# Counting comparisons with wider matmuls, and subtracting gelu rows in pairs

### What does this kernel compute?

```python
def balanced_assignment(scores):
    taken = jnp.zeros((T,), dtype=bool)
    for e in range(E):
        s = jnp.where(taken, -jnp.inf, scores[:, e])
        _, idx = jax.lax.top_k(s, C)
        parts.append(idx)
        taken = taken.at[idx].set(True)
    return jnp.concatenate(parts)
...
T, E, C = 8192, 8, 1024
routed = feat[sort_by_expert].reshape(E, C, D)          # D = 256
h = layer_norm(routed, ln_g, ln_b)
h = gelu(einsum('ecd,edf->ecf', h, w1) + b1[:, None, :])   # F = 1024
h = einsum('ecf,efd->ecd', h, w2) + b2[:, None, :]
out = routed + h
```

### What was edited?

The per-partition sum on DVE goes. PE multiplies the ones matrix with the comparison bits themselves, the two halves of the 64 columns added in PSUM, so that 7 x 32 sums come out; DVE then sums each group of 32 out of PSUM before it takes the digit. The counts, ranks and lists get other columns of bank 7. The subtraction for `hlo` is done for two chunks at a time, with four `hf` buffers in place of two, and `down` waits for the pair.

```diff
-        cnt = sb("cnt", [P, 7], BF16)
+        cnt = sb("cnt", [P, 7])
-        hf = sb("hf", [P, 2, MT])
+        hf = sb("hf", [P, 4, MT])
+        HALF = NT // 2
+        RANKS = 16
+        COUNTS = 512 - 7 * HALF
...
-                wait_after(ac, S.hlo_ready, g - 1)
-                ac.activation(hf[:, f % 2, :], banks[f % 2][:, :], ACT.Gelu_apprx_tanh, bias=b1s[:, e % 2, f:f + 1]
+                wait_after(ac, S.hlo_ready, g // 2 - 1)
+                ac.activation(hf[:, f % 4, :], banks[f % 2][:, :], ACT.Gelu_apprx_tanh, bias=b1s[:, e % 2, f:f + 1]
...
-                ac.activation(hhi[:, f, :], hf[:, f % 2, :], ACT.Copy).then_inc(S.hhi_ready, 1)
+                ac.activation(hhi[:, f, :], hf[:, f % 4, :], ACT.Copy).then_inc(S.hhi_ready, 1)
... count_above
-                ve.wait_ge(S.above_ready, STEPS * q + v + 1)
-                with nc.allow_low_precision(reason="counts up to NT are exact in bfloat16"):
-                    ve.tensor_reduce(cnt[:, 0:n], above[:, 0:n, :], AX.X, ALU.add).then_inc(S.cnt_ready, 1)
... take_digit
+                n = 3 if v == 0 else 7
                 ve.wait_ge(S.cnt_psum, STEPS * q + v + 1)
+                ve.tensor_reduce(cnt[:, 0:n], banks[7][:, COUNTS:COUNTS + n * HALF].rearrange("p (n t) -> p n t", t=HALF),
+                                 AX.X, ALU.add).then_inc(S.cnt_summed, 1)
+                ve.wait_ge(S.cnt_summed, STEPS * q + v + 1)
...
-                    ve.tensor_scalar(flag[:, :], banks[7][:, 0:7], C - 0.5, None, ALU.is_ge, ALU.add,
+                    ve.tensor_scalar(flag[:, :], cnt[:, :], C - 0.5, None, ALU.is_ge, ALU.add,
... low_h
+                if f % 2 == 0:
+                    return
                 ve.wait_ge(S.hhi_ready, FC * (2 * e + kb) + f + 1)
-                ve.tensor_tensor(hlo[:, f, :], hf[:, f % 2, :], hhi[:, f, :], ALU.subtract).then_inc(S.hlo_ready, 1)
+                a, b = slice(f - 1, f + 1), slice((f - 1) % 4, (f - 1) % 4 + 2)
+                ve.tensor_tensor(hlo[:, a, :], hf[:, b, :], hhi[:, a, :], ALU.subtract).then_inc(S.hlo_ready, 1)
... count_round
-                pe.wait_ge(S.cnt_ready, STEPS * q + v + 1)
+                pe.wait_ge(S.above_ready, STEPS * q + v + 1)
-                mm(banks[7][:, 0:n], ones16[:, :], cnt[:, 0:n], start=True, stop=True).then_inc(S.cnt_psum, 1)
+                for h in range(2):
+                    x = mm(banks[7][:, COUNTS:COUNTS + n * HALF], ones16[:, :], above[:, 0:n, h * HALF:(h + 1) * HALF],
+                           start=(h == 0), stop=(h == 1))
+                x.then_inc(S.cnt_psum, 1)
... down
-                pe.wait_ge(S.hlo_ready, FC * k + f + 1)
+                pe.wait_ge(S.hlo_ready, (FC * k + f) // 2 + 1)
```

More of the change, by code:

```diff
@@ L222, in tower @@
             score_step scores_saved pool_go dve_go pe_go
-            cand_ready above_ready cnt_ready cnt_psum flag_ready inc_ready thr_ready thr_first
+            cand_ready above_ready cnt_summed cnt_psum flag_ready inc_ready thr_ready thr_first
             masked_ready gteq_ready rank_psum place_steps place_of_ready taken_ready onehot_ready list_psum listf_ready list_ready
@@ L686, in take_list @@
                 wait_after(ac, S.list_ready, q)
-                ac.activation(listf[:, :], banks[7][:, 64:64 + 2 * CT_], ACT.Copy).then_inc(S.listf_ready, 1)
+                ac.activation(listf[:, :], banks[7][:, 0:2 * CT_], ACT.Copy).then_inc(S.listf_ready, 1)
             def round_b2(e):
@@ L1113, in take_digit @@
                     return
+                n = 3 if v == 0 else 7
                 ve.wait_ge(S.cnt_psum, STEPS * q + v + 1)
+                ve.tensor_reduce(cnt[:, 0:n], banks[7][:, COUNTS:COUNTS + n * HALF].rearrange("p (n t) -> p n t", t=HALF),
+                                 AX.X, ALU.add).then_inc(S.cnt_summed, 1)
+                ve.wait_ge(S.cnt_summed, STEPS * q + v + 1)
                 if v == 0:
-                    ve.tensor_scalar(inc[:, :].bitcast(I32), banks[7][:, 0:3], C - 0.5, -1.0, ALU.is_ge, ALU.mult
+                    ve.tensor_scalar(inc[:, :].bitcast(I32), cnt[:, 0:3], C - 0.5, -1.0, ALU.is_ge, ALU.mult
                                      ).then_inc(S.thr_first, 1)
@@ L1154, in place_tokens @@
                 ve.wait_ge(S.place_of_ready, 1)
-                rk = banks[7][:, 128:128 + 4 * NT].rearrange("p (a g n) -> p a g n", a=2, g=2)
+                rk = banks[7][:, RANKS:RANKS + 4 * NT].rearrange("p (a g n) -> p a g n", a=2, g=2)
                 for g in range(2):
@@ L1539, in rank_round @@
                 g = gteq[:, :, :].rearrange("p g n -> p (g n)")
-                mm(banks[7][:, 128:128 + 2 * NT], later16[:, :], g, start=True, stop=True)
-                mm(banks[7][:, 128 + 2 * NT:128 + 4 * NT], ones16[:, :], g, start=True, stop=True
+                mm(banks[7][:, RANKS:RANKS + 2 * NT], later16[:, :], g, start=True, stop=True)
+                mm(banks[7][:, RANKS + 2 * NT:RANKS + 4 * NT], ones16[:, :], g, start=True, stop=True
                    ).then_inc(S.rank_psum, 1)
@@ L1549, in list_piece @@
                 for j in range(i * JS, (i + 1) * JS):
-                    x = mm(banks[7][:, 64:64 + 2 * CT_], onehot[:, j // GROUP, :, j % GROUP], tokhot[:, j, :],
+                    x = mm(banks[7][:, 0:2 * CT_], onehot[:, j // GROUP, :, j % GROUP], tokhot[:, j, :],
                            start=(j == 0), stop=(j == NT - 1))
```

### What does the profiler show before the change?

How to read it: one execution, slowest core, us unless ns; L and a number is a source line. 1 busy time by engine, 2 the same in 40 slices (tenths; PEclk the granted TensorE clock), 3 DMA queues, 4 the chain that set the end, 5 groups by cost and what they waited for, 6 DMA issues and landing times.

```text
span 870.2 us, 15042 instructions
## 1 busy us (share of the span) xinstructions
PE 776.0 (89%) x4837; PEld 663.3 (76%) x4837; DVE 721.0 (83%) x1634; ACT 602.8 (69%) x1240; POOL 345.7 (40%) x460
## 2 busy tenths in 40 slices
PE   6999999999999999521499999999999999899996
PEld 5878888888888887410288888878888888798996
DVE  5589999999999999968889898998989989548441
ACT  2589898899889998410475856757667576685772
POOL 5234666665555547420404304334043240432421
PEclk9999999999999999865599999999999999999999
DMA  7311222222222211010403304123041140411210
GB/s 192 118 41 33 57 58 60 63 59 64 65 60 57 58 41 51 24 49 1 152 1 97 100 1 159 43 79 116 9 159 44 24 159 20 159 43 31 63 37 25
DMA packets 33807, 58.11 MB, mean 67 GB/s; under 512 B 5614, under 2 KB 25538, under 8 KB 33730
## 3 DMA queue, kind: packets, MB, share of 16 engines
q0 software_dynamic: 9216, 28.06, 12.0%
q1 hardware_dynamic: 23554, 28.47, 10.0%
q10 hardware_dynamic: 960, 0.63, 0.2%
HBM read 40.23 MB, written 16.91 MB: 66 GB/s over the span
## 4 chain that ended last, share of the span: by engine, by line
PE 27%; DVE 16%; issue 6%; DMA 5%; POOL 2%; ACT 2%; POOLq 0%; DVEq 0%; ACTq 0%
PE bank L1583 13%; PE bank L1600 12%; DMA hrow<-h_rows,lists 5%; DVE onehot L1200 4%; DVE hlo L1248 2%; POOL hrow L492 1%; DVE above L1104 1%; PE bank L1416 1%; DVE xhat L1256 1%; DVE cnt L1108 1%; DVE nlo L1244 1%; DVE lohot L1185 1%; DVE tokhot L1190 1%; ACT nbT L716 1%; PE bank L1598 1%
## 5 line engine op out<-in xcount | busy, mean ns | idle before, releaser
L492 POOL DMA_INDIRECT hrow<-h_rows,lists x64 | 71.2, 1112 | 241.9 <-DVE lists L1211 222.3
L1600 PE MATMUL bank<-w2hi,hhi 128*128 128x256 f32 x512 | 148.5, 290 | 0.0
L1600 PE MATMUL bank<-w2lo,hhi 128*128 128x256 f32 x512 | 144.6, 282 | 0.0
L1600 PE MATMUL bank<-w2hi,hlo 128*128 128x256 f32 x512 | 144.5, 282 | 0.0
L735 ACT ACTIVATE hf<-bank,b1s 128x512 f32<-128x512 f32 x128 | 87.3, 682 | 79.6 <-DVE hlo L1248 38.4
L1248 DVE TENSOR_TENSOR hlo<-hf,hhi 128x512 fp32r<-128x512 f32 x128 | 87.6, 688 | 53.6 <-ACT hhi L742 52.8
L499 POOL DMA_INDIRECT out_rows<-xhat,lists x64 | 66.7, 1042 | 108.5 <-DVE xhat L1256 93.0
L1410 PE MATMUL bank<-proj,eT 128*128 128x265 f32 (+1 forms) x384 | 99.3, 395 | 1.5 <-DVE r L972 1.5
L1600 PEld LDWEIGHTS bank<-w2hi,hhi 128*128 128x128 f32 x512 | 97.6, 191 | 1.7
L1600 PEld LDWEIGHTS bank<-w2lo,hhi 128*128 128x128 f32 x512 | 97.8, 191 | 1.2
L1600 PEld LDWEIGHTS bank<-w2hi,hlo 128*128 128x128 f32 x512 | 97.5, 190 | 0.0
(11 more groups left out here) (209 smaller groups left out, 1914.3 us busy)
## 6 DMA issues: line engine op xcount, KB each, us to landing
h_rows<-hrow SPq DMA_DIRECT2D x16, 520.0 KB, 3.4
w1s<-in_w SPq DMA_DIRECT2D x8, 1024.0 KB, 5.0
w2s<-in_w SPq DMA_DIRECT2D x8, 1024.0 KB, 8.9
erow<-in_table,row_of POOLq DMA_INDIRECT x64, 3.7
b2s<-in_b SPq DMA_DIRECT2D x8, 128.0 KB, 3.3
hrow<-h_rows,lists POOLq DMA_INDIRECT x64, 3.1
out_rows<-xhat,lists POOLq DMA_INDIRECT x64, 2.7
work<-in_proj ACTq DMA_DIRECT2D x1, 340.0 KB, 3.9
```

What stands on the lines that cost most here:

```text
L492: pl.indirect_dma_start(grow[:, kb, s, :], None, h1_rows, which).then_inc(g_rows[kb][s], 16)
L1600: x = mm(banks[2 + s][:, 0:D], h[:, f, a], w[:, f, :], start=False, stop=(f == FC - 1 and n == 2))
```

### How fast was the old version?

| | |
|---|---|
| time, median of 3 runs | 870.32 us (869.97 to 872.02) |
| profiled execution, time / span | 871.94 us / 870.2 us |
| busy share PE / DVE / ACT / POOL | 89% / 83% / 69% / 40% |
| chain that ended last | PE 27%, DVE 16%, issue 6%, DMA 5% |
| `hlo` subtraction, 128 x 512 (DVE) | x128, 688 ns |
| `w1lo` subtraction, 128 x 1,024 (DVE) | 1,215 ns |
| 398 to 420 us (search for expert 0) | PE busy 3.48, DVE 19.67 of 22 us; granted clock 0.50 |
| 467 to 518 us (an expert) | PE busy 49.44, DVE 46.27 of 51 us; granted clock 1.00 |
| 497 to 548 us | PE busy 48.33, DVE 45.60 of 51 us; granted clock 0.97 |

### What was expected?

From about 445 us on PE was taken to bound the kernel, with DVE nearly as full. The terms 8.5 - 6.5 + 1.5 - 0.5 gave +3 us: 873.3 us, range 866 to 879.

### Did it help?

The edit cost 2.8% of the run time.

The changed kernel takes 894.54 us (median of 3, 894.21 to 897.48) against 870.32 us: a ratio of 1.0281, 95% interval 1.0255 to 1.0307, 24.2 us slower. The profiled execution has a span of 892.5 us.

The account below looks back on a forecast made before the run.

Parts of the forecast that it names:

- the likeliest case: Whole kernel: slower, chance 0.43, against 0.32 for within 0.3% and 0.25 for faster.
- The paired subtraction: On DVE: one subtraction of about 1.22 us in place of 2 x 0.69, freeing another 1.3 us per expert.
- The wide counting matmuls: On PE under the experts' matmuls: two wide for one narrow, 0.17 us more per step, 50 steps, about 8.5 us.
- the lone search for expert 0: Search that stands alone: two wide matmuls lengthen each step, about 1.5 us more over ten steps.
- the search for expert 1: Half-hidden search: returns 0.5 us of what the search for expert 0 loses.
- The time given back: PE's waits under the experts' matmuls: shorter because DVE is freed and PE arrives later, about 6.5 us returned.
- VectorE's own savings: Per expert on DVE: sums from 0.62 to about 0.39 us free 2.3 us, paired subtraction another 1.3 us.
- the waits for the gathered rows: On PE, 6.0 us in all: should mostly go, as the row list is written about a microsecond sooner.
- The forecast's way to a faster kernel: Freed DVE and ACT time removes most one-hot waits, clock stays 1.00, about 1.5 us per expert: 864 us; faster 0.25.
- waits for one-hot rows: On PE, 6.4 us: mostly stay, as DVE keeps its work between ranks and one-hots.

### Why was the prediction wrong?

The direction was right: slower was the likeliest case, at 0.43. The size was not: +3 us were forecast and +24.2 measured, outside the range up to 879 us. Even the direction came mainly from something else than the cost that was forecast: with the wide counting matmuls and the short sum alone the kernel took 877.3 us against 870.8, 6.6 us more.

**The main cause, which no term of the sum held.** The paired subtraction was priced by its busy time on VectorE, as a gain, and its place in VectorE's order was not looked at. In the change the pair stands where its second chunk stood, and in the first block of six of the eight experts that place is behind the digit of search step 6. That digit needs a count that TensorE makes directly ahead of the matmuls that need the pair. So TensorE, which bounds this stretch, waited for a chain of sum, digit and pair: 2.33 us per expert, 14.0 us in 6 waits. Of the 22.3 us that the profiled span grew, TensorE's waits make 14.1 (31.1 us against 17.0) and its busy time 8.2 (423.3 us against 415.1, from 430 us on). With the pair put ahead of that digit, and all else of the change kept, the kernel took 879.4 us, 15.1 us less. With the kernel before changed only in that each first chunk, still subtracted singly, stood behind that digit, it took 879.4 us in place of 870.8, with 8.4 us of the same waits. With the pairs and the four gelu buffers alone, the sum left on VectorE, it took 888.5 us, with 11.8 us of them. VectorE took the instructions in the order in which they were written: in the trace the pair, whose inputs were ready at 611.52 us, began at 614.12, behind the digit, though VectorE stood idle for 1.13 us in between. The Trainium skill says so of this engine (TensorE: Matmul & The Clock Gate, section "Architectural detail: the array is 16× 32×32, not 1× 128×128": ScalarE and VectorE are strict first-in, first-out), and the trace agrees, with those two times.

**The wide counting matmuls: right in kind, too dear in size.** 0.17 us more per step was forecast, 8.5 us in all. The trace has 0.10: among `down` matmuls, 0.12 us apart, the stretch from the matmul before the count to the second one behind it was 0.36 us with the narrow matmul and 0.46 with the two wide ones. The narrow one thus already cost 0.12 (0.36 less two distances of 0.12), where the forecast had 0.07, and the wide pair 0.22. Fifty steps make 5 us, an estimate from these distances. The counting part alone, on the kernel before, cost 6.6 us, where about 1.3 us more are the lone search for expert 0: its step went from 2.42 to 2.55 us, ten times. For that search 1.5 us were forecast, so this term came out, though the first row list came only 0.3 us later in the changed kernel, where the search had begun 0.5 us sooner (at 376.57 in place of 377.07 us); the 0.5 us to be regained in the search for expert 1 was not measured by itself.

**The time given back: forecast 6.5 us, measured none.** VectorE's own savings came as priced (the sum 0.39 us, the pair 1.22 us), and the row list was written sooner behind its last matmul, 1.37 us in place of 2.35 in the two experts compared. But the waits for the gathered rows went only from 6.0 to 5.3 us in the changed kernel, and all of TensorE's waits without the 14.0 us were 17.1 us against 17.0. From the list to the first matmul on the gathered rows there were 14.0 to 14.2 us before and 14.0 after, and in one of the two experts TensorE also came sooner to that place, as a wait of 0.94 us for gelu was gone. With the counting alone TensorE's waits were 16.8 us, with the whole change and the pair ahead of the digit 17.9. VectorE mostly follows counts here that TensorE makes at fixed places: its idle time ahead of them rose from 2.5 to 40.9 us in the changed kernel, while it was busy 22 us less.

**The rest adds up.** 15.1 us for the order and 6.6 us for the counting leave about 2.5 us of the 24.2 for the paired subtraction in a better place; the two kernels that differ by it took 879.4 and 877.3 us, and 2.4 us of short waits for pairs remain. The two halves of the change cost 17.7 us (pairs) and 6.6 us (counting) when each was made alone, 24.3 together; that this meets the 24.2 is partly luck, as the pairs alone also lost time to a lower granted clock, 0.944 in the mean of the span, that the whole change did not have. The forecast's way to a faster kernel, with the 6.4 us of waits for one-hot rows gone and a clock of 1.00 that saves 1.5 us per expert, did not come: those waits fell to 5.1 us, and the mean granted clock of the span was 0.953 before and 0.956 after. Nor do its terms give the 864 us named: for six experts they make 15.4 us off 873.3, so 858.

### What carries over to other kernels?

When instructions are merged on an engine that works in order, the merged one can start only when the inputs of the last of them are there, and is easily left in that one's place: list what stands between the first one's old place and the new one, and ask of each whether it waits for the engine that waits for the result. Look for the waits of the bounding engine that a saving on another engine will shorten; here 22 us less on VectorE bought nothing, and one new wait of 2.33 us on TensorE in six experts cost 15 us. Before giving up such a merge, try moving it ahead of the waiting instruction: that one exchange of lines returned most of the loss, though it did not make the change worth having.

### What did the runs show of the hardware that was not expected?

Behind three of the six waits of 2.33 us TensorE also ran slower for a while. The windows of the kernel after, behind the wait that ends at 615.41 us, and of the kernel with the pair ahead of the digit, each from the first `down` matmul of the block to the next count (us; busy us and count of PE, PEld, DVE, ACT, POOL; granted clock, DMA share, GB/s):

```profile
615.41:620.34 4.93, 4.93 (x29) 4.89 (x29) 0.70 (x2) 1.09 (x3) 1.75 (x2) 0.65 0.27 84
```

```profile
605.40:608.83 3.43, 3.43 (x29) 3.38 (x29) 1.67 (x7) 3.33 (x7) 2.71 (x3) 1.00 0.29 80
```

The same 29 matmuls take 4.93 us at a mean granted clock of 0.65 and 3.43 us at 1.00; from 616.54 us on, matmuls start 0.21 us apart in place of 0.12, which is the lower of the two levels, 1.2 in place of 2.4 GHz. The engine had stood 2.33 us until 615.41, and its first matmuls behind the wait still ran 0.12 us apart. The Trainium skill (TensorE: Matmul & The Clock Gate, "What's actually happening") says that the clock is gated by how busy the engine has been lately; a pause followed by the lower level agrees with that. But the same wait was not always followed by it: in the changed kernel the granted clock stayed at 1.00 behind three of the six (from 556.69 to 561.60 us, for one), while with the pairs alone it fell to 0.50 behind five of six waits of 1.9 to 2.0 us, and behind none of the six waits of 1.4 us when only the order was changed. What decides between them was not found. Over the whole span of the changed kernel it does not show as a loss, 0.956 against 0.953, as other stretches ran at the higher level that had not before (the `up` matmuls with the low weights took 396 ns in the mean in place of 404). And a matmul of 7 columns between others was far from free: it cost 0.12 us of the stream, as much as one of 256 columns, and widening it to two of 224 cost only 0.10 us more.
